# A gated delta stage rearranged: convolution shared out between three engines, two table preloads, softplus and values ahead of the norms, and a new order of the block transfers

**Profiler page.** How to read it: one execution, slowest core, us unless ns; L and a number is a source line. 1 busy time by engine, 2 the same in 40 slices (tenths; PEclk the granted TensorE clock), 3 DMA queues, 4 the chain that set the end, 5 groups by cost and what they waited for, 6 DMA issues and landing times. The chain is left out here.

```text
span 2594.2 us, 43133 instructions
## 1 busy us (share of the span) xinstructions
PE 2178.6 (84%) x15292; PEld 1484.0 (57%) x15292; DVE 1745.1 (67%) x4383; ACT 1437.3 (55%) x3696; POOL 718.5 (28%) x472
## 2 busy tenths in 40 slices
PE   5999988999986999986447887777776989889998
PEld 4878865665543656553347773433423767665657
DVE  6777758878846888765556663356465989646874
ACT  3555546787754877766311116564544767235762
POOL 0000005554502645430133330000010879133000
PEclk9999998999998999999668898888986989887998
DMA  1000011011102011101022220000001222100010
GB/s 58 14 14 19 9 61 31 20 32 23 25 6 78 22 26 26 26 13 50 1 64 56 56 47 1 12 12 3 7 13 33 82 74 74 68 12 1 2 68 18
DMA packets 79492, 81.47 MB, mean 31 GB/s; under 512 B 28688, under 2 KB 64272, under 8 KB 78256
## 3 DMA queue, kind: packets, MB, share of 16 engines
q1 hardware_dynamic: 79280, 78.72, 10.6%
HBM read 53.94 MB, written 8.52 MB: 24 GB/s over the span
## 5 line engine op out<-in xcount | busy, mean ns | idle before, releaser
L1142 POOL TENSOR_TENSOR window_s<-window_s,window_soft 128x512 f32<-128x512 f32 x128 | 133.1, 1041 | 301.1 <-DVE window_soft L1172 301.1
L1232 DVE CUSTOM_DVE_ANT_0 window_s<-ps,window_mask,window_nrn 128x128 f32<-128x128 f32 x512 | 148.6, 346 | 95.7 <-PE ps L900 52.3
L1063 ACT ACTIVATE window_s<-window_s,window_soft 128x128 f32<-128x128 f32 x512 | 197.8, 394 | 2.5 <-DVE window_soft L1232 2.5
L3177 DVE TENSOR_TENSOR_SCAN mamba_bx<-ps,mamba_ab 128x256 f32<-128x256 f32 x256 | 154.6, 667 | 20.2 <-PE ps L2963 20.2
L1150 POOL TENSOR_TENSOR window_pa<-window_pa,window_pb 128x1024 f32<-128x1024 f32 x64 | 151.3, 2364 | 39.3 <-DVE window_pb L1214 39.3
L833 PE MATMUL ps<-window_wa,window_sh 128*128 128x512 f32 x256 | 128.8, 628 | 26.3 <-DVE window_pb L1214 14.6
L3347 ACT ACTIVATE rope_p<-ps,rope_mx 128x128 f32<-128x128 f32 (+1 forms) x256 | 104.3, 419 | 52.9 <-DVE rope_mx L3401 52.9
L2960 PE MATMUL ps<-mamba_m,mamba_xt 128*128 128x129 f32 x512 | 102.9, 283 | 29.8 <-ACT mamba_m L3035 20.6
L1073 ACT ACTIVATE window_pt<-ps 128x512 f32<-128x512 f32 x128 | 69.7, 595 | 85.6 <-PE ps L911 85.5
L3065 POOL TENSOR_TENSOR h<-mamba_bx,mamba_cbr 128x1024 f32<-128x1024 f32 x32 | 89.3, 2796 | 96.6 <-DVE mamba_bx L3177 96.1
L580 POOL TENSOR_TENSOR linattn_y<-linattn_y,linattn_wa 128x512 f32<-128x512 f32 x24 | 28.3, 1180 | 302.5 <-DVE linattn_xn L619 302.5
(11 more groups left out here) (614 smaller groups left out, 6201.3 us busy)
## 6 DMA issues: line engine op xcount, KB each, us to landing
mamba_cbr<-mamba_c SPq DMA_DIRECT2D x32, 512.0 KB, 3.6
window_vs<-window_vt SPq DMA_DIRECT2D x64, 128.0 KB, 2.3
delta_xi<-delta_x SPq DMA_DIRECT2D x16, 512.0 KB, 4.7
switch_w<-in_switch_w SPq DMA_DIRECT2D x4, 2048.0 KB, 10.1
window_wa<-in_window_wa SPq DMA_DIRECT2D x4, 1152.0 KB, 6.7
linattn_wb<-in_linattn_wb SPq DMA_DIRECT2D x6, 513.0 KB, 3.5
window_wb<-in_window_wb SPq DMA_DIRECT2D x4, 537.5 KB, 7.8
window_sh<-y SPq DMA_DIRECT2D x16, 128.0 KB, 3.7
```

What stands on the lines that cost most here:

```text
L1063: a = nc.scalar.activation(s[:, k % 2, e, c, :], s[:, k % 2, e, c, :], ACT.Exp, scale=-1.0, bias=soft[:, k % 2, e, 1, c:c + 1], accum_out= ...
L1142: nc.gpsimd.tensor_tensor(s[:, k % 2, e], s[:, k % 2, e], soft[:, k % 2, e, 3, :].unsqueeze(2).to_broadcast([P, QC, P]), ALU.mult)\
L1232: v = nc.vector.tensor_tensor_reduce(s[:, k % 2, e, c, :], K.ps[:, B_S + e, toks(c, P)], mask[:, k % 2, :], nrn[:, k % 4, h:h + 1], 3e38, ...
L3177: g = nc.vector.tensor_tensor_scan(g_buf(k)[:, LEN * q:LEN * (q + 1)], K.ps[:, v_bank(k) + q // 2, at0:at0 + LEN], a_buf(k)[:, LEN * q:LEN ...
```

**Starting point.**

| | us |
|---|---|
| median of 3 runs (lowest, highest) | 2596.14 (2592.07, 2597.77) |
| profiled execution: time, span | 2595.97, 2594.2 |
| granted TensorE clock, mean over the span | 0.922 |
| the stage in the span: preparation, loop, tail | 1179.6 to 1292.1, to 1572.3, to 1626.5 |
| busy over the whole span: PE, DVE, ACT, POOL | 2178.6, 1745.1, 1437.3, 718.5 |

**Reference program.**

```python
h = _rmsnorm(_layernorm(x, ln1_g, ln1_b), rms_in_w)
q = _causal_conv_silu(h @ Wq, conv_q_w)          # 4 taps along the tokens, then silu
k = _causal_conv_silu(h @ Wk, conv_k_w)
v = _causal_conv_silu(h @ Wv, conv_v_w)          # twice as wide as q or k
q, k = _l2norm(q) * Kd ** (-0.5), _l2norm(k)     # per head of 32
g = -jnp.exp(A_log) * jax.nn.softplus(h @ Wa + dt_bias)
beta = jax.nn.sigmoid(h @ Wb)
def step(S, inp):                                # scan over the tokens
    q_t, k_t, v_t, g_t, b_t = inp
    S = S * jnp.exp(g_t)[..., None, None]
    kv = jnp.einsum('bhk,bhkv->bhv', k_t, S)
    S = S + k_t[..., :, None] * ((v_t - kv) * b_t[..., None])[..., None, :]
    return (S, jnp.einsum('bhk,bhkv->bhv', q_t, S))
o = _rmsnorm(o, o_norm_w) * jax.nn.silu(gate)    # gate = h @ Wg
x = x + o @ Wo
x_out = gelu(_layernorm(x, ln2_g, ln2_b) @ W2 + b2) + x
```

**Modification.** The convolution: the scaled last tap of q, k and the first half of v is written by ScalarE from PSUM together with the copy (two activations for each window); VectorE keeps three taps of three inputs. The second half of v goes second instead of last, to a third padded tile that lies in `pt`, and its four taps are four accumulating matmuls with diagonal matrices that VectorE builds (`taps`); ScalarE takes its silu from PSUM. The order behind it: the Ln and Exp set is preloaded after the sigmoid, the Exp of softplus comes ahead of the squares, v is transposed and multiplied, and the sums of g are formed, ahead of the norms of q and k; the copies of beta and g go to `pt`; in the norms Exp follows Ln for q and then for k. In the loop SyncE stores and loads the masked products of `b + 1` ahead of the wait for the inverted blocks of `b`, and the rows of `substitute` are divided otherwise. In the tail the Ln and Exp set is preloaded ahead of the last layer norm. The diff, cut (left out: names of semaphores, waits that follow from the new order, moved lines that stand once as added):

```diff
     xi = [st.sb(f"xi{i}", [P, SEQS, LEN + PAD]) for i in range(2)]
+    CONVS = 3
...
-    rep_b, rep_g = K.ln_xc, K.ln_sq
...
     pt = st.sb("pt", [P, 4, 2, H, P])
+    rep_b, rep_g = (pt[:, 2 * i:2 * i + 2].rearrange("p b u h n -> p (b u h n)") for i in range(2))
+    xi.append(pt[:, :, :, :, :].rearrange("p b u h n -> p (b u h n)")[:, 0:SEQS * (LEN + PAD)]
+              .rearrange("p (s n) -> p s n", n=LEN + PAD))
...
+    taps = bm[:, 0, 0]
...
-            def to_blocks(b):
+            def store_u(b):
...
+
+            def load_u(b):
...
-            def from_blocks(b):
+            def store_w(b):
...
+                for i in range(2):
+                    sp.dma_start(blocks(dram_x[2 * (b % 2) + i, :]), w16[:, i]).then_inc(st.w_stored, 16)
+
+            def load_x(b):
+                if b >= 2:
...
-                for i in range(2):
-                    sp.dma_start(blocks(dram_x[2 * (b % 2) + i, :]), w16[:, i]).then_inc(st.w_stored, 16)
...
-            to_blocks(0)
-            from_blocks(0)
-            to_blocks(1)
+            store_u(0)
+            load_u(0)
+            store_u(1)
+            load_u(1)
+            store_w(0)
+            load_x(0)
             for b in range(1, SEQS):
-                from_blocks(b)
                 if b + 1 < SEQS:
-                    to_blocks(b + 1)
+                    store_u(b + 1)
+                    load_u(b + 1)
+                store_w(b)
+                load_x(b)
...
-            for i in range(4):
+            for n, i in enumerate((0, 3, 1, 2)):
                 for j in range(NJ):
...
-                    nc.tensor.matmul(K.ps[:, 4 * ((i + 1) % 2) + j, :], w_in[i], h[:, toks(j)], start=True, stop=True)\
+                    nc.tensor.matmul(K.ps[:, 4 * ((n + 1) % 2) + j, :], w_in[i], h[:, toks(j)], start=True, stop=True)\
...
+            pe.wait_ge(st.diag, 1)
+            for j in range(NJ):
+                pe.wait_ge(st.x_in, at(2, j))
+                pe.wait_ge(st.tap, at(1, j))
+                for k in range(4):
+                    mm = nc.tensor.matmul(seqs(K.ps[:, 4 + j, :]), taps[:, k, :], xi[2][:, SPW * j:SPW * (j + 1), k:k + LEN],
+                                          start=(k == 0), stop=(k == 3))
+                mm.then_inc(st.v_conv, 1)
             pe.wait_ge(st.x_in, 4 * NJ)
+            pe.wait_ge(st.tap, 3 * NJ)
             for n in range(NT):
-                mm = nc.tensor.matmul(K.ps[:, 7, 8 * n:8 * n + 8], h[:, toks(n, P)], wab, start=True, stop=True)
+                mm = nc.tensor.matmul(K.ps[:, 0, 8 * n:8 * n + 8], h[:, toks(n, P)], wab, start=True, stop=True)
...
-            for i in range(2):
-                for j in range(NJ):
...
-            pe.wait_ge(st.g_done, 1)
-            nc.tensor.matmul(K.ps[:, 4, 0:NH], upto, g, start=True, stop=True)
-            nc.tensor.matmul(K.ps[:, 4, NH:2 * NH], after, g, start=True, stop=True).then_inc(st.csum_ready, 1)
             for m in range(NT // 2):
-                pe.wait_ge(st.silu_done, 4)
+                pe.wait_ge(st.silu_done, NJ + 3)
...
+                if m == 1:
+                    pe.wait_ge(st.g_done, 1)
+                    nc.tensor.matmul(K.ps[:, 4, 0:NH], upto, g, start=True, stop=True)
+                    nc.tensor.matmul(K.ps[:, 4, NH:2 * NH], after, g, start=True, stop=True).then_inc(st.csum_ready, 1)
+            for i in range(2):
...
+                    nc.tensor.matmul(K.ps[:, j, :], head32, (K.ln_xc, K.ln_sq)[i][:, toks(j)], start=True, stop=True)\
...
             for j in range(NJ):
                 pe.wait_ge(st.rep_done, 2)
-                pe.wait_ge(st.k_done, j + 1)
...
-            for j in range(NJ):
                 pe.wait_ge(st.decay_exp, 1)
                 pe.wait_ge(st.v_done, NT // 2)
                 for t in range(TPW):
                     mm = nc.tensor.matmul(K.ps[:, 4 + j, toks(t, P)], rep_g[:, toks(TPW * j + t, P)], upto,
                                           start=True, stop=True)
                 mm.then_inc(st.gb_ready, 1)
+            for j in range(NJ):
+                pe.wait_ge(st.l2_done, at(1, j))
...
+            for j in range(NJ):
+                pe.wait_ge(st.k_done, j + 1)
...
+            for n, i in enumerate((0, 3, 1, 2)):
+                buf = (0, 2, 1, 0)[n]
...
-            for i in range(4):
+                    act.wait_ge(st.in_ready, at(n, j))
+                    if n == 3:
+                        act.wait_ge(st.conved, 1)
...
+                    nc.scalar.activation(xi[buf][:, SPW * j:SPW * (j + 1), PAD:], seqs(src), ACT.Copy).then_inc(st.x_in, 1)
+                    if i < CONVS:
+                        nc.scalar.activation(cv[i][:, toks(j)], src, ACT.Copy, scale=conv_w[i][3]).then_inc(st.tap, 1)
+            for j in range(NJ):
+                act.wait_ge(st.v_conv, j + 1)
+                nc.scalar.activation(cv[3][:, toks(j)], K.ps[:, 4 + j, :], ACT.Silu).then_inc(st.silu_done, 1)
+            for i in range(CONVS):
                 act.wait_ge(st.conved, i + 1)
                 nc.scalar.activation(cv[i], cv[i], ACT.Silu).then_inc(st.silu_done, 1)
             act.wait_ge(st.ab_copied, 1)
             nc.scalar.activation(tile_h(beta), ab2[:, :, 4:8], ACT.Sigmoid).then_inc(st.beta_done, 1)
+            nc.scalar.preload_act_table_set("natural_log_exp_and_others")
+            act.wait_ge(st.sp_abs, 1)
+            nc.scalar.activation(e_, e_, ACT.Exp, scale=-1.0).then_inc(st.sp_e, 1)
...
+            act.wait_ge(st.csum_ready, 1)
+            nc.scalar.activation(sm[:, 8:10, :].rearrange("p a n -> p (a n)"), K.ps[:, 4, 0:2 * NH], ACT.Exp)\
...
-            act.wait_ge(st.sp_abs, 1)
-            nc.scalar.activation(e_, e_, ACT.Exp, scale=-1.0).then_inc(st.sp_e, 1)
-            act.wait_ge(st.csum_ready, 1)
-            nc.scalar.activation(sm[:, 8:10, :].rearrange("p a n -> p (a n)"), K.ps[:, 4, 0:2 * NH], ACT.Exp)\
-                .then_inc(st.decay_exp, 1)
...
+            nc.scalar.preload_act_table_set("natural_log_exp_and_others")
             inner.act(act, 1)
...
-            for i in range(4):
-                dve.wait_ge(st.x_in, at(i, NJ - 1))
+            for i in range(CONVS):
...
+                dve.wait_ge(st.tap, at(i, NJ - 1))
...
-                nc.vector.tensor_scalar(seqs(cv[i]), xi[i % 2][:, :, 3:3 + LEN], conv_w[i][3], None, ALU.mult)\
-                    .then_inc(st.conv, 1)
                 for k in (2, 1, 0):
-                    dve.wait_ge(st.conv, 3 * i + 3 - k)
-                    nc.vector.scalar_tensor_tensor(seqs(cv[i]), xi[i % 2][:, :, k:k + LEN], conv_w[i][k], seqs(cv[i]),
...
+                    nc.vector.scalar_tensor_tensor(seqs(cv[i]), x[:, :, k:k + LEN], conv_w[i][k], seqs(cv[i]),
                                                    ALU.mult, ALU.add).then_inc(st.conved if k == 0 else st.conv, 1)
+                if i == 0:
+                    for k in range(4):
+                        v = nc.vector.tensor_scalar(taps[:, k], K.ident, conv_w[3][k], None, ALU.mult)
+                    v.then_inc(st.diag, 1)
...
+            dve.wait_ge(st.beta_done, 1)
+            for m in range(NT // 2):
+                dve.wait_ge(st.v_turned, m + 1)
+                nc.vector.tensor_tensor(v_tm[:, 2 * m:2 * m + 2, :].rearrange("p n (h v) -> p (n h) v", v=VD),
+                                        K.ps[:, 5 + m % 2, :].rearrange("p (n v) -> p n v", v=VD),
+                                        beta[:, 2 * H * m:2 * H * (m + 1)].unsqueeze(2).to_broadcast([P, 2 * H, VD]),
+                                        ALU.mult).then_inc(st.v_done, 1)
+            dve.wait_ge(st.g_done, 1)
+            for rep, src in ((rep_g, g), (rep_b, beta)):
+                nc.vector.tensor_copy(rep.rearrange("p (n k) -> p n k", k=KD),
+                                      src.unsqueeze(2).to_broadcast([P, NH, KD])).then_inc(st.rep_done, 1)
+            dve.wait_ge(st.decay_exp, 1)
+            nc.vector.tensor_tensor(bg, beta, eg, ALU.mult).then_inc(st.beta_decay, 1)
             for i in range(2):
...
-            dve.wait_ge(st.decay_exp, 1)
-            dve.wait_ge(st.beta_done, 1)
-            nc.vector.tensor_tensor(bg, beta, eg, ALU.mult).then_inc(st.beta_decay, 1)
-            for m in range(NT // 2):
-                dve.wait_ge(st.v_turned, m + 1)
...
-            dve.wait_ge(st.l2_done, 2 * NJ)
-            for rep, src in ((rep_b, beta), (rep_g, g)):
-                nc.vector.tensor_copy(rep[:, :].rearrange("p (n k) -> p n k", k=KD),
-                                      src.unsqueeze(2).to_broadcast([P, NH, KD])).then_inc(st.rep_done, 1)
...
-                        substitute(b + 1, 0, 4)
+                        substitute(b + 1, 0, 7)
                     subtract(b, 4, 0)
                     if sub:
-                        substitute(b + 1, 4, 8)
+                        substitute(b + 1, 7, 9)
                     subtract(b, 4, 1)
                     if sub:
-                        substitute(b + 1, 8, 12)
```

(45 more changed lines are left out.)

32 lines of the change are left out of this document (11 added, 21 removed).

**Predicted.** It took a chain, not a full engine, to bound preparation and tail; in the loop, VectorE waited for `ub` and TensorE for masked products. Preparation -19.4, loop -8, tail -10.6 sum to -38: from 2596.14 to 2558 us, range 2546 to 2574.

**After the run.** Change in run time: -1.3%.

The changed kernel takes 2562.38 us (median of 4, 2562.14 to 2567.52) against 2596.95 (4 runs, 2592.07 to 2600.88) on the same chip: a ratio of 0.9871, interval 0.9859 to 0.9884, 34.6 us less. The forecast was 2558. The profiled execution took 2562.57 us, its span 2560.8.

What follows compares the result with a forecast made beforehand.

Steps and rivals of the forecast that it cites:

- Preparation: -21.4: Stage's start to TensorE's loop entry: shorter chain of convolution, softplus, norms and `qg`, entry 21.4 us ahead.
- +2.0 for a cold entry: Loop's first matmuls: a longer pause ahead of them slows them, giving back 2.0 us; preparation net -19.4.
- Loop: -8: Rounds of the loop: `ub` loaded ahead shortens them, -8 us in all, bounds -16 and +4.
- The round before and the one after save about 1 each by the same ring: Loop rounds either side of the five priced ones: about 1 us saved in each.
- The ring: Loop: blocks done at 19.9 plus 9.2 us through DRAM make 29.1 per round, and this transfer becomes the bound.
- Tail: -9.3 - 1.3 = -10.6: Tail: last affine norm without table reloads -9.3, output norm's Exp load off the path -1.3; bounds -9 and -12.
- Full clock in the loop, 2550: Rival: pause before `delta_first` harmless, loop gives 16 us instead of 8; chance 0.2.
- Loop flat, 2566: Rival: the loop gives nothing, 2566 us; chance 0.3 together with the cold convolution.
- Cold convolution: Rival: TensorE's added convolution at half clock, v 13.8 us later, 2572 us; chance 0.3 together with the flat loop.
- Slower, by SyncE's queue: Rival: store and load of `ub` delay the blocks in seven rounds, 2628 us at 10 per round; chance 0.04.
- Nothing happens: Rival: preload does not keep table sets and the ring takes the rest, 2590 to 2600 us; chance 0.04.
- it can go either way: Loop, TensorE's 2.8 us pause ahead of `delta_first`: full or half clock may follow; half taken in three of five rounds.

Runs made afterwards that it cites:

- e3: Kernel before with the preparation's part of the change alone: 2569.59 us, ratio 0.9906.
- e8: Changed kernel with the second half of v convolved on VectorE again, its last tap on ScalarE, no TensorE convolution: 2565.54 us, ratio 0.9889.
- e2: Kernel before with the loop's part alone, SyncE's new order and the new split of the substitution rows: 2594.5 us, ratio 1.000.
- e5: Changed kernel with substitution rows 14 and 15 moved ahead of the last level's first subtraction: 2535.39 us, ratio 0.9765.
- e1: Kernel before with only the tail's preload of the Ln and Exp table: 2581.7 us, ratio 0.9946.
- e9: Changed kernel with four unused 512-column matmuls filling TensorE's pause ahead of `delta_first`, rounds 1 to 7: 2567.07 us, ratio 0.989.
- e4: Changed kernel with the old split of the substitution rows, SyncE's new order kept: 2558.44 us, ratio 0.9853.
- e10: Changed kernel with rows 14 and 15 first and four unused matmuls in the pause ahead of `delta_first`: 2540.0 us, ratio 0.9782.
- e12: Changed kernel with rows 14 and 15 first and two unused matmuls ahead of `delta_first` in rounds 1 to 5 alone: 2529.91 us, ratio 0.9761.
- e11: e5 with rows 9 and 10 also moved behind the masked products: 2534.79 us, ratio 0.9765.
- e6: Changed kernel with three unused 512-column matmuls at the start of rounds 1 to 7: 2560.18 us, ratio 0.986.
- e7: Changed kernel with rows 14 and 15 first and two unused matmuls at the start of each round: 2537.86 us, ratio 0.9794.

**Why the prediction was right, and which terms were off.**

**The sum.** 2558 forecast, 2562.4 measured, in the range. The mechanisms held in the main; the loop's term was twice what came of it. Against the traces the loop's term was 4 us too large, the tail's 2.4 and the preparation's 1 (its chain 2 shorter than forecast, its first norm 2.9 longer). Other stages, whose code is the same, gave 3.4 that the forecast didn't count; that this covers most of the loop's error is luck.

**Preparation: -21.4, and +2.0 for a cold entry.** The changed stage began 0.5 later, and its first norm at half clock put 2.9 more on it; with these 3.4 taken off, the text's points stand against the trace as follows. End of convolution 1231.5, found 1231.2. Step behind the Exp of softplus 1240.7, found 1240.5. `g` at 1244.1, found 1243.8. Exp of k 1262.3, found 1260.4 (1263.83 in the trace); end of `qg` 1270.7, found 1268.6. So the chain was 2 us shorter than forecast from the norms on (L1678 follows the v transposes without a pause), and it gave 22.6 in e3's clean comparison. The added matmuls took 13.90, where 13.8 was taken. The cold entry is there: entry to first round 38.49 against 36.58, +1.9 for the forecast's +2.0. The forecast had the three silus that ScalarE still owes after the last window; it didn't draw from them that the quarter on TensorE is worth little, which e8 shows (2 us). The other 20 are left for the rest of the edit, the last taps on ScalarE and the new order behind the convolution, which no run parts.

**Loop: -8 (without the entry); measured -3.9.** The five rounds from 1340.92 to 1496.07 took 155.15 against 160.28, 5.1 less for the text's 5.9. "The round before and the one after save about 1 each by the same ring" is the step that failed: they were 30.18 for 30.17 and 25.70 for 24.51. The ring itself is as described: 9.2 us of transfer forecast, 9.27 found; blocks done at 19.9, 19.4 found in the round at full clock; 31.8 for a round at half clock, 32.5 found; TensorE's wait for `x` about 2 us, 2.0 found. Alone the edit gave nothing that could be timed (e2). And e5 shows what the text named in half a sentence, "because the last rows now stand behind a subtraction": moving them alone, with the transfer as it was, took 27 us off, 21.3 of them in the trace's loop. The forecast took the new order as given and priced it; it didn't ask what the other place for two rows would give.

**Tail: -9.3 - 1.3 = -10.6; measured -8.2.** Both parts were right. The norm's six loads are worth 9.2 in e1, and in the changed kernel TensorE's pause ahead of L1852 (the projection of the gated output, 4.92 us before) is 3.50, so 1.4 for the output norm's Exp. What was not priced is that TensorE came out of the loop at half clock: the last outputs, the sums of squares and L1852 (10.11 us for 9.11) took 2.5 longer together. The timed -14.0 of e1 is larger than its trace's tail, and that difference stays open. The Trainium skill ("ScalarE: Activation LUTs", What ACT_TABLE_LOAD costs) puts a switch at about 2.66 us with its drain. By it six would be 16; the trace of e1 has 9.2, with the loads' rows 7.7 of them, so it does not agree here. No run isolates a drain.

**The rivals.** *Full clock in the loop, 2550*: full clock was kept behind the pause in two of five rounds; e2 kept it there in three and e9 in all, and neither gained. In both the blocks still waited for the subtraction, and half clock came back at the start of rounds; a loop at full clock throughout was not run with the new split. *Loop flat, 2566*: the loop's -3.9 lies midway between this and the forecast's -8, as the measured 2562.4 does. *Cold convolution*: 13.90 us excludes it. *Slower, by SyncE's queue*: the store of `ub` took 3.2 us until its load could go (1386.74 to 1389.93), not 6.1, and held nothing; with the old split it did hold the blocks, by 0.3 us (e4). *Nothing happens*: the loads are gone from the norm in the trace, and the time moved.

**What to carry to other kernels.**

Where a round is a ring (rows on one engine, a way through DRAM, products on another), ask of each piece of work ahead of the ring's last step what it waits for: two rows of 2 us that stood behind a subtraction were worth 21 us of the trace's loop, while the whole edit of the loop gave less than 8. Price a moved piece in both places, and look for the third. When work goes to an idle engine, look at who takes its result and what stands behind that in program order: ScalarE's three silus, which wait behind TensorE's last window though two of their inputs are long done, ate most of what its convolution saved. And a wait shown on one engine (VectorE's 4.30 for `ab`) is not yet a cost: follow what ends last.

**What the runs showed of the hardware.**

TensorE's clock after a pause. In rounds 1 to 5 of each trace, the stretch from `delta_first` over the next four groups of eight matmuls takes 4.5 us at full clock (2.4 GHz) and up to 7.9 where most of them ran at half (1.2 GHz). By the pause ahead of them:

| pause | kernels | full | partly half | mostly half |
|---|---|---|---|---|
| filled | e9, e10, e12 | 15 | 0 | 0 |
| 0.85 to 1.27 us | e11 | 5 | 0 | 0 |
| 1.75 to 1.83 us | after, e2, e5, e6, e7, e8 | 11 | 13 | 6 |
| 4.45 to 5.18 us | before, e1, e3, e4 | 0 | 0 | 20 |

(Full: 4.46 to 4.54; partly: 6.16 to 6.17; mostly: 6.6 to 7.9.) The forecast's "it can go either way" for the pause between was right, though it had 2.8 us for what became 1.8. The Trainium skill ("TensorE: Matmul & The Clock Gate", HAM oscillation) has bursts between waits for transfers of 3 to 5 us start cold each time. The traces agree for pauses of 4.5 us, in 20 of 20 rounds; they have half clock behind pauses of 1.8 us too, shorter than those it describes, in 19 of 30, and none behind 1.3 us.

The same code in stages behind the edit took from 956.0 us (e5) to 967.7 (before) in these traces, with other granted clocks: 1.2% of that part, as much as some of the edits here. The five kernels with rows 14 and 15 first have 956.0 to 960.8 and, but for e1's 960.1, the others 964.2 to 967.7. Whether the stage ahead sets this, or the single execution, is not shown.
